# A Mamba block and a mixture of experts on one core: the clearing of the slots held back, and the expert weights loaded from ScalarE's queue

### What does this kernel compute?

```python
# x: (32, 256, 128) float32; everything is float32
h = layernorm(x) * (1 + ca) + sa
x = x + ga * ssm(h)                      # selective scan, 256 channels, 16 states
h = layernorm(x) * (1 + cb) + sb
x = x + gb * ffn(h)                      # attention, then the experts:

probs = softmax(xn.reshape(-1, 128) @ router_weight)       # 8192 tokens, 8 experts
top_p, top_i = top_k(probs, 2);  top_p = top_p / sum(top_p)
# each expert takes its tokens in order, up to a capacity
act = gelu(einsum('ech,ehf->ecf', exp_in, moe_w1))         # 128 -> 512
exp_out = einsum('ecf,efh->ech', act, moe_w2)              # 512 -> 128
moe = zeros.at[padded_ids].add(exp_out * padded_probs)
out = hidden_after_attn + moe
```

### Which lines change?

The sync queue waits until the last pieces of x and of its transpose have landed before it starts the 74 clearing writes. In the expert stage the sync queue keeps the seat's register load and the fetch of the rows. ScalarE gets the expert's register load and both weight loads: two tiles ahead of its loop, and the weights of tile c + 2 at the head of its step c, ahead of the GELUs of tile c. The load of tile c + 2 waits for `made` >= c.

```diff
--- before.py
+++ after.py
@@ -271,6 +271,8 @@
                 sp.dma_start(dst, t[name]).then_inc(weights_late, 16)
             rows = t["slots"][0:SLOTS, :].rearrange("(n p r) d -> n p (r d)", p=P, r=8)
             blank = t["con"][:, CONST_COLS + BLANK_AT:].rearrange("p (k x) -> p k x", k=NBLANK)
+            sp.wait_ge(x_late, 16)
+            sp.wait_ge(xT_late, 16)
             for k in range(SLOTS // BLANK):
                 sp.dma_start(rows[k], blank[:, k % NBLANK, :]).then_inc(cleared, 16)
             sp.wait_ge(weights_late, 16 * len(later))
@@ -1392,14 +1394,10 @@
         @block.sync
         def _(sp):
             for c in range(N):
-                expert = sp.value_load(E.expert_no[0:1, c:c + 1], min_val=0, max_val=NE - 1)
                 seat = sp.value_load(E.first_seat[0:1, c:c + 1], min_val=0, max_val=SLOTS // SEAT - 1)
                 wait(sp, turned, c - NX + 1)
                 wait(sp, weight_ready, c - NX + 1)
                 sp.dma_start(xr[c % NX][:], src[:, bass.ds(seat, 1), :, :]).then_inc(x_in[c % NX], 16)
-                wait(sp, made, c - NW + 1)
-                sp.dma_start(w1[c % NW][:], t["w1"][:, bass.ds(expert, 1), :]).then_inc(w_in[c % NW], 16)
-                sp.dma_start(w2[c % NW][:], t["w2"][:, bass.ds(expert, 1), :, :]).then_inc(w_in[c % NW], 16)
 
         @block.tensor
         def _(pe):
@@ -1438,8 +1436,18 @@
 
         @block.scalar
         def _(act):
+            def load_weights(c):
+                expert = act.value_load(E.expert_no[0:1, c:c + 1], min_val=0, max_val=NE - 1)
+                wait(act, made, c - NW + 1)
+                act.dma_start(w1[c % NW][:], t["w1"][:, bass.ds(expert, 1), :]).then_inc(w_in[c % NW], 16)
+                act.dma_start(w2[c % NW][:], t["w2"][:, bass.ds(expert, 1), :, :]).then_inc(w_in[c % NW], 16)
+
+            for c in range(NW - 1):
+                load_weights(c)
             for c in range(N):
                 wait(act, made, c - 1)
+                if c + NW - 1 < N:
+                    load_weights(c + NW - 1)
                 for f in range(2):
                     act.wait_ge(hidden, 2 * c + f + 1)
                     nc.scalar.activation(hid[c % 2][:, 2 * f:2 * f + 2, :], pH[c % 2][:, 2 * f:2 * f + 2, :],
```

### What does the profiler show before the change?

The page is one execution under the profiler, slowest core; times in us unless marked ns, Lnnn a source line. Parts: engine busy times, 40 slices in busy tenths (PEclk is TensorE's granted clock), DMA queues, the critical chain, the costliest instruction groups (busy, mean ns, idle before and its releaser), DMA issues. The chain is left out here.

```text
span 1507.3 us, 23771 instructions
## 1 busy us (share of the span) xinstructions
PE 1210.2 (80%) x8626; PEld 743.3 (49%) x8626; DVE 1093.8 (73%) x1997; ACT 810.7 (54%) x1126; POOL 649.6 (43%) x610
## 2 busy tenths in 40 slices
PE   5599999999999998885568887875308888888868
PEld 2243434343434343324445565654207777777758
DVE  5499999999999999996926788784614444444423
ACT  3788888888888887535965555431002222222210
POOL 6454555555546151202223337765743444444430
PEclk9699999999999999997868999985559999999988
DMA  9999000000000000000000001111124555555538
GB/s 352 303 325 320 23 0 0 0 1 0 0 0 1 0 1 0 0 0 0 1 2 3 3 3 37 39 49 40 52 86 133 173 178 174 171 169 176 174 111 325
DMA packets 68757, 129.24 MB, mean 86 GB/s; under 512 B 10784, under 2 KB 29376, under 8 KB 68256
## 3 DMA queue, kind: packets, MB, share of 16 engines
q1 hardware_dynamic: 57696, 105.54, 22.0%
q0 software_dynamic: 8640, 17.97, 3.4%
q10 hardware_dynamic: 2304, 4.20, 0.7%
HBM read 105.52 MB, written 62.16 MB: 111 GB/s over the span
## 5 line engine op out<-in xcount | busy, mean ns | idle before, releaser
L722 DVE TENSOR_TENSOR_SCAN g<-a,w 128x1024 f32<-128x1024 f32 x256 | 561.0, 2262 | 17.2 <-ACT a L455 12.9
L326 PE MATMUL yp<-g,diag_cb 128*128 128x512 f32 x1024 | 481.6, 609 | 40.5 <-DVE g L722 39.2
L326 PEld LDWEIGHTS yp<-g,diag_cb 128*128 128x128 f32 x1024 | 185.2, 191 | 326.1 <-issue 225.6
L455 ACT ACTIVATE a<-dt,A 128x1024 f32<-128x1024 f32 x256 | 287.8, 1147 | 107.3 <-DVE g L722 106.8
L1500 POOL DMA_INDIRECT sums<-eyo,etoken x142 | 136.3, 960 | 211.2 <-DVE eyo L1481 189.0
L1445 ACT ACTIVATE ehid<-e_pH 128x512 f32<-128x512 f32 x142 | 84.8, 597 | 250.0 <-PE e_pH L1418 250.0
L1481 DVE TENSOR_SCALAR eyo<-e_pY,eweight 128x128 f32<-128x128 f32 x142 | 43.3, 346 | 165.4 <-PE e_pY L1427 165.4
L556 POOL TENSOR_TENSOR u<-u,tap 128x1024 f32<-128x1024 f32 x42 | 99.2, 2361 | 129.8 <-ACT tap L406 125.9
L1099 POOL DMA_INDIRECT slots<-rows,idx x128 | 124.6, 973 | 52.7 <-issue 36.4
L1427 PEld LDWEIGHTS e_pY<-w,ehid 128*128 128x128 f32 x1136 | 140.0, 194 | 3.9
L1427 PE MATMUL e_pY<-w,ehid 128*128 128x128 f32 x1136 | 140.0, 277 | 0.0
(11 more groups left out here) (222 smaller groups left out, 1847.2 us busy)
## 6 DMA issues: line engine op xcount, KB each, us to landing
slots<-in_con SPq DMA_DIRECT2D x74, 528.0 KB, 18.7
w<-in_w SPq DMA_DIRECT2D x142, 256.0 KB, 3.0
exr<-slots SPq DMA_DIRECT2D x71, 132.0 KB, 2.6
bufH<-sums SPq DMA_DIRECT2D x8, 512.0 KB, 10.8
bufA<-sums SPq DMA_DIRECT2D x8, 512.0 KB, 12.0
out<-cfo ACTq DMA_DIRECT2D x16, 256.0 KB, 5.6
bufH<-in_x SPq DMA_DIRECT2D x1, 3072.0 KB, 13.5
bufX<-in_xT SPq DMA_DIRECT2D x1, 3072.0 KB, 20.6
```

The costliest lines, as they stand in the source:

```text
L326: i = nc.tensor.matmul(yp[h][:, q * CH:(q + 1) * CH], E.diag_cb[:, h, n, :], g_[j % G_RING][:, q * CH:(q + 1) * CH], start=(n == 0), stop= ...
L455: nc.scalar.activation(a[j_ring(g, j)][:], dt[g % 2][:, h, :], ACT.Exp, scale=E.A[:, h, n:n + 1]).then_inc(decay_ready, 1)
L722: nc.vector.tensor_tensor_scan(g_[j % G_RING][:], a[j_ring(g, j)][:], w[:], 0.0, ALU.mult, ALU.add).then_inc(scanned, 1)
```

### How fast was the old version?

| what | before |
|---|---|
| median of 3 runs | 1506.69 us (1502.92 to 1507.92) |
| the profiled execution's own time | 1509.07 us |
| its span | 1507.3 us |
| TensorE busy | 1210.2 us (80%) |
| VectorE busy | 1093.8 us (73%) |
| ScalarE busy | 810.7 us (54%) |
| GpSimd busy | 649.6 us (43%) |
| one clearing write (74 of 528 KB), issue to landing, median | 18.7 us |
| one weight load (142 of 256 KB), issue to landing, median | 3.0 us |
| one fetch of rows (71 of 132 KB), issue to landing, median | 2.6 us |

### Did it help?

The kernel now needs 1.4% less time.

The changed kernel takes 1483.19 us (median of 4 runs, 1480.12 to 1488.3), the kernel before 1505.26 us (4 runs, 1502.92 to 1507.92). The ratio is 0.9856, 95% interval 0.9823 to 0.989: faster by 1.4%, some 22 us. The forecast was 1502.7 us with a range from 1488 to 1522.

A forecast was written before the change was run, and what follows sets the result against it. The prediction took the expert loop to be set by TensorE and what it waits for. Loop -1 us, entry -3 us and clearing 0 summed to -4 us, giving 1502.7 us, range 1488 to 1522.

The forecast's parts named there:

- The pace before: Expert loop: nine tiles counted from POOL's 18 stores in 40 us, so 4.44 us a tile before the change.
- The wait for rows: Expert loop: turning a tile began 0.65 us late, its rows fetched behind the previous tile's weights; this wait would go.
- The new ring through ScalarE: Expert loop: 2.32 us to the issue, issues 0.81, GELUs 1.2, release 0.1; 4.43 us a tile, about -1 us.
- The two GELUs: ScalarE in the expert loop: two GELUs of 0.60 us each, taken as 1.2 us per tile.
- The rival named there: Expert loop: ScalarE's load or delayed GELU costs 0.25 us more a tile, adding 18 us, about 1520 us; slower 0.28.
- The register load on ScalarE: Expert loop: it runs while TensorE narrows and should stay hidden; no time added.
- a shorter ring of 4.3 us: Expert loop: overlapping GELUs and a quicker release give 4.3 us a tile and 1493 us; faster 0.44.
- The entry: Start of the expert stage: second tile's rows, waited for 3.66 us, are issued back to back, saving about 3 us.
- The clearing: Clearing writes at the start: held back, they end some 10 us later, nothing waits for them; 0 us.

### Why was the prediction wrong, point by point?

The outcome, a kernel of 1483.19 us against 1505.26, ratio 0.9856 (0.9823 to 0.989), has one main cause: in the expert loop, rows are no longer issued behind the weight loads of the tile before, and a tile takes 4.31 us instead of 4.61, over 70 steps 20.6 of the 25.9 us by which the spans of the two profiled executions differ (some 3.4 of the 20.6 go with a granted clock that twice was lower, as the last point shows). With the rows taken ahead of the weights and nothing else, on the old single queue, the wait for rows was gone, a tile took 3.98 us and the kernel 1463.37 us (ratio 0.9718, 0.968 to 0.9756): in the loop it is the order that mattered, not the second queue. With the clearing held back alone the ratio was 1.0002 (0.9974 to 1.003).

- **The pace before, said to be 4.44 us a tile. This step failed.** It came from 18 stores counted in a window of 40 us, taken for nine whole tiles. From the first to the last scaled tile the pace is (1458.84 - 1136.17) / 70 = 4.61 us. A window holds a whole number of instructions and not a whole number of tiles: between scaled tiles the same window gives (1235.10 - 1203.63) / 7 = 4.50 us. So counting made 0.05 of the error, and the other 0.11 came from the choice of the window: of the five slowest steps of the loop (8.20, 7.75, 6.26, 6.05 and 5.97 us) it has only the last. The error, 0.17 us a tile, is 12 us in the sum.
- **The wait for rows was forecast to go, and it went, but its mechanism was not worked out.** Its size, 0.65 us, was read from one tile; between 1140 and 1420 us there were 48 such waits of 1.1 us on average (52.5 us in all), and none in the changed kernel. The old pace was a ring that spans two tiles: the end of a narrowing releases the weights of tile c, and their first load is issued; 2.16 us later the rows of tile c + 1 are issued (two issues and two register loads are in between); 2.69 us later they are turned; 4.12 us later the next-but-one release comes. These are medians over the tiles of the trace, and (2.16 + 2.69 + 4.12) / 2 = 4.49 us, the median step. So for the most part short steps, down to 3.73 us, alternate with steps of about 5 us, and one tile says little. The mean is higher since some fetches of rows took longer (up to 4.3 us) and two steps ran in part at the lower clock. With the register loads moved out of this ring, its first part fell from 2.16 to 1.05 us, its second rose to 3.4, and a tile took 4.38 us. The timeline of the kernel before shows one such ring, with steps of 2.17, 2.70 and 4.12 us:

```profile
1226.24 0.33 SPq L1401 DMA_DIRECT2D w<-in_w  x1
...
1228.41 0.38 SPq L1399 DMA_DIRECT2D exr<-slots  x1
...
1231.11 0.20 PEld L1410 LDWEIGHTS e_pX<-con,exr 128*128 128x128 f32 x2 [0.21 <-DMA exr<-slots]
...
1235.23 0.33 SPq L1401 DMA_DIRECT2D w<-in_w  x1
```
- **The new ring through ScalarE was forecast at 4.43 us and measured at 4.30.** The mechanism was right: with the loads put behind the GELUs instead of ahead of them, a tile took 3.97 us and the kernel 1461.41 us, and the wait for GELUs was gone. Its terms were: narrowing to issue 2.22 us (forecast 2.32), issues 0.88 (0.81), GELUs 1.09 (1.2), release 0.11 (0.1). The two GELUs were priced as a sum of two that stood apart; issued back to back they overlap by 0.1 us. This is 0.13 us a tile, 9 us in the sum. The rival named there, an issue from ScalarE that costs 0.25 us a tile more, did not come: the two issues cost 0.07 us more. The register load on ScalarE was forecast as hidden, and it was: the four terms add up to 4.30 us without it.
- **Both errors pointed the same way.** A change from 4.61 to 4.31 was taken for one from 4.44 to 4.43. As the loop repeats 70 times, 0.3 us a tile are 21 us. The forecast did name a shorter ring of 4.3 us, but gave it 1493 us, because that too started from 4.44.
- **The entry, forecast at -3 us: the size is right, in part by luck.** From the last scatter to the first scaled tile 21.96 us became 18.99. The mechanism named, a turn of the second tile that no longer waits 3.66 us for its rows, is there; in the changed kernel it waited 0.38:

```profile
1123.66 0.69 PE L1408 MATMUL e_pX<-con,exr 128*128 128x128 f32 x2 [0.38 <-DMA exr<-slots]
```

  Three parts that were not forecast nearly cancelled: the first rows, now fetched beside the first weights, took 3.8 us to land instead of 2.2, their issue came 0.7 us sooner after the last scatter, and from the first widening to the first scaled tile it took 7.17 us instead of 7.82, where the granted clock reached 1.00 sooner (3.05 us after the first widening began, against 4.35). Rows fetched early were not enough by themselves: with the rows three tiles ahead on the single queue the entry took 21.83 us, as the first widening then waited 2.98 us for its weights, which were issued behind those rows.
- **The clearing, forecast at 0: right within 0.3%.** The last scan began at 673.5 us before, at 674.9 with the whole change and at 673.2 with the clearing held back alone. The clearing ended at 165.6 us instead of 156.9, a shift of 8.7 us (forecast: some 10) that nothing waited for. The 1.9 us that the stages ahead of the experts were shorter by arise after the scan stage, when no clearing is under way, and they are no more than the spread between executions: the last scatter came at 1114.2 us before and at 1112.3 with the change, but at 1117.6 and 1117.2 us in two kernels whose program up to there is that of the kernel before.
- **A part not forecast: the granted clock.** In the kernel before, two stretches of the loop ran at a lower granted clock. The busy times of one of them, 1150 to 1160 us:

```profile
core 0: us, PE busy (x) PEld busy (x) DVE busy (x) ACT busy (x) POOL busy (x), PEclk, DMA share, GB/s
1150.00:1160.00 10.00, 8.15 (x43) 7.55 (x44) 3.70 (x17) 2.36 (x4) 3.24 (x4) 0.83 0.39 117
```

  and PE's timeline there, whose first line shows the wait that came ahead of it:

```profile
1151.85 0.44 PE L1410 MATMUL e_pX<-con,exr 128*128 128x128 f32 x2 [2.60 <-DMA exr<-slots]
1152.12 2.55 PE L1418 MATMUL e_pH<-exT,w 128*128 128x256 f32 x8
...
1154.46 2.98 PE L1427 MATMUL e_pY<-w,ehid 128*128 128x128 f32 x16
1157.29 0.38 PE L1410 MATMUL e_pX<-con,exr 128*128 128x128 f32 x2
1157.50 1.89 PE L1418 MATMUL e_pH<-exT,w 128*128 128x256 f32 x8
```

  After 2.60 us of waiting for rows the widening took 2.55 us instead of 1.89 and the narrowing 2.98 instead of 1.95: part of this tile ran at the lower of the two levels, 1.2 instead of 2.4 GHz. The two steps of that kind took 8.20 and 7.75 us, together 7 us over the median step. Of these, 3.4 us are the longer matmuls: 1.7 us here, and 1.7 in the other (2.73 instead of 1.89 and 2.81 instead of 1.95). The rest is the wait ahead of them. In the changed kernel the granted clock is 1.00 in every stretch from 1131 to 1434 us, so some 3.4 of the 20.6 us can be put down to the clock. With the clearing held back alone, where the wait for rows stays, there were again two such steps (7.58 and 8.09 us). A wait for rows stood ahead of each fall, 2.60 and 2.14 us in the kernel before, 1.97 and 2.48 us with the clearing held back. But other waits as long were followed by no lower clock, such as this one of 2.31 us in the kernel before, with a widening of 1.89 us behind it:

```profile
1260.16 0.44 PE L1410 MATMUL e_pX<-con,exr 128*128 128x128 f32 x2 [2.31 <-DMA exr<-slots]
1260.44 1.89 PE L1418 MATMUL e_pH<-exT,w 128*128 128x256 f32 x8
```

  So the length of the wait alone does not settle it, and what brought the clock down stays open.

### What carries over to other kernels?

Take the pace of a loop from its first and last step, not from a count in a short window, and when the steps alternate look for a ring over two of them. Before moving a load to an engine's queue, ask which instruction of that engine stands behind it: here the two issues ahead of the GELUs were 0.88 us of a ring of 4.30 us, and put behind them they stood in no ring that set the pace (3.97 us). A mere change of order on the old queue brought 2.8% where the move brought 1.4%. Once a ring is cut the next limit is near: both better orders ended at 3.98 and 3.97 us a tile with an occasional wait for the weights, above the 3.73 us of an undisturbed step.

### What did the runs show of the hardware that was not expected?

- Issuing a transfer earlier behind another large one is partly paid back: rows issued 0.61 us after the issue of the last weight load landed in 3.2 us, those issued 1.7 us after it in 2.6 us (medians).
- Two GELUs of 128 x 512 issued back to back took 1.09 us, while one alone takes 0.60.
- Two register loads on the sync queue's way cost 1.11 us: with both moved ahead of the wait for the weights' buffers, the time from the first weight issue to the next rows fell from 2.16 to 1.05 us, 0.56 us for each. The rows of one are 0.27 us for the load itself, 0.15 for register arithmetic and 0.02 for an assertion (medians); the rest is gaps. The Trainium skill gives a floor of about 600 ns for a `tensor_load` in "DMA: Bandwidth & Descriptors", section "Latency and other measured facts". This case measured 0.56 us for each with all that stands around it, near that floor, while the load instruction alone took 0.27 us, less than half of that floor.
